# Transposed scores as two products of 64 stationary columns, with TensorE's pair loop unrolled

## The chip, the cores and the metric

The kernel runs on one core of a Trainium2 chip. The metric is device time in microseconds (us). Five engines work side by side and wait for one another with semaphores: TensorE (PE, with its weight loads listed apart as PEld), VectorE (DVE), ScalarE (ACT), GpSimd (POOL) and SyncE (SP), which issues the DMA transfers.

## The reference

Eight graphs of 1024 nodes with 256 features go through four attention layers. The first two have one head. The third and the fourth have eight heads of 32 features; these are the layers of the title:

```python
# third layer (the fourth: other masks, a norm ahead of it, and a feed-forward part behind it)
q = (x @ Wq.T + bq).reshape(b, n, H, DK).transpose(0, 2, 1, 3)   # k and v likewise; H = 8, DK = 32
logits = jnp.einsum('bhqd,bhkd->bhqk', q, k) / np.sqrt(DK)
logits = logits + jnp.log(jnp.clip(adj, ADJ_MIN, None))[:, None, :, :]
attn = jax.nn.softmax(logits, axis=-1)
out = jnp.einsum('bhqk,bhkd->bhqd', attn, v)
out = out.transpose(0, 2, 1, 3).reshape(b, n, d) @ Wo.T + bo
return _layer_norm(x + out, gamma, beta)
```

The mask is a factor on the exponentials, which is what adding its logarithm ahead of the softmax comes to.

## The kernel before

Every engine has a program of its own, written out by hand; nothing schedules it. TensorE, ScalarE, VectorE and GpSimd each take their instructions in the order of the code, and semaphores with running counts (`att(...)` works a count out from graph, layer and head) tie them together. A loop `Fori(1, B)` on each engine goes over the graphs, and the last graph is written out behind it.

A layer of eight heads takes 8 x 8 steps, a head and a tile of 128 keys (T = 8) at a time. In `heads`, heads 0 and 1 are written out, heads 2 to 5 are two turns of an inner loop over pairs of heads (`pe.Fori`, L635), and heads 6 and 7 are written out again. A step of `head` issues on TensorE, in this order:

- **S**, the scores for the maximum (L583, `scores_for_maximum`), of the head two ahead: 128 queries by 1024 keys, two bf16 products of 128 stationary columns and 512 moving columns, into PSUM banks 0 to 3 in turn. VectorE reduces them to a row maximum (L1034). Heads 6 and 7 have no S, as there is no head two ahead.
- **St**, the transposed scores (L570), of the head itself: 128 keys by 1024 queries, again two bf16 products of 128 stationary columns (the 128 keys of the tile, 97 rows deep: the 32 features as high and low parts, and a row for the maximum), into banks 4 and 5. ScalarE takes the exponential of each half (L798) into one of four buffers (`RING`).
- **V**, the products with the values (L604, `with_values`), of the tile three before (`LAG`): `v_head` is 64 columns wide (32 features and 32 columns of ones, which give the sums of the softmax). The two halves of the queries go to partitions 0 to 63 and 64 to 127 of one bank, so that each is a product of 64 stationary columns in its own half of TensorE's array. They are f32, and the trace has two matrix instructions and two weight loads for each f32 product.

Between the exponential and V, the tile is multiplied with the mask, even tiles on VectorE (L1026), odd ones on GpSimd (L1280). At the third tile of a head (`rows_now`), the maxima of the next head are transposed ahead of S (L591, 8 stationary columns); L591 waits until the exponentials of the first two tiles are done (`exp_done`), since it writes into bank 5, and the second half of St waits for ScalarE's copy of those rows (`rows_taken`). In heads 6 and 7 VectorE also inverts sums of the softmax (L1005), multiplies with them (L1207), and in the third layer makes the masks of the fourth (L1016).

VectorE casts the eight maxima of a head to bf16 (L1040) at its end. All other stages (projections L492 and L500, one-headed attention L694, L536, L546, the feed-forward part) lie ahead of and behind these two layers.

Of the kernel before, what the change touches and what calls it, by code (L numbers as in the profile page):

```python
# [25 lines left out]
P = 128  # L26
# [4 lines left out]
HALF = 512  # L31
H = 8
# [3 lines left out]
AUG = 3 * DK + 1  # L36
# [61 lines left out]
def build(nc, a, out):  # L98
    B = out.shape[0]
    with ExitStack() as ctx:  # L100
# [3 lines left out]
        def sem(name):  # L104
            return ctx.enter_context(nc.semaphore(name))


        ps = ctx.enter_context(nc.psum_tensor("ps", [P, 8, HALF], F32))
# [14 lines left out]
        q_aug = region_q[:, :].bitcast(BF16).rearrange("p (h n) -> p h n", h=H)  # L123
        k_aug = region_k[:, :].bitcast(BF16).rearrange("p (h n) -> p h n", h=H)
# [102 lines left out]
        st_done = sem("st_done")  # L227
# [46 lines left out]
        def att(b, layer, h, per, c):  # L274


            pair, k = h
            return (b * (2 * H) + pair * 2) * per + (layer * H + k) * per + c
# [3 lines left out]
        def ahead(head, n=1):  # L282
            pair, k = head
            return pair, k + n
# [6 lines left out]
        def max_rows_in(b, layer, h, i):  # L291

            return att(b, layer, h, 8, -8 * i)

        def number(head):
            pair, k = head
            return pair * 2 + k
# [17 lines left out]
        def wait_all_emptied(eng, b, name, n):  # L315

            na, nd = emptied_before(name, n - 1)
            last_a = UNITS[PLACE[(name, n - 1)]][2] == "A"
            eng.wait_ge(act_emptied, times(b, N_ACT) + na + last_a)
            eng.wait_ge(dve_emptied, times(b, N_DVE) + nd + (not last_a))  # L320
# [121 lines left out]
        def _(pe):  # L442

            pe.wait_ge(setup_in, 16 * len(setup_dmas))
            for c in range(C):
                for o in range(C):
                    nc.tensor.matmul(ps[:, 0, c:c + 1], fcw[:, o, c * P:(c + 1) * P], cols["k_w"][:, o:o + 1],
                                     start=(o == 0), stop=(o == C - 1))
                for o in range(C):
                    nc.tensor.matmul(ps[:, 1, c:c + 1], fcw[:, o, c * P:(c + 1) * P], cols["q_w"][:, o:o + 1],  # L450
                                     start=(o == 0), stop=(o == C - 1))
            pe.wait_ge(setup_dve, 1 + 3 * C)
            for i, key in enumerate(("q_w", "k_w")):
                for o in range(C):
                    nc.tensor.matmul(ps[:, 2 + i, 0:1], bias_rep[:, 0, o, :], cols[key][:, o:o + 1],
                                     start=(o == 0), stop=(o == C - 1))

            for i, key in enumerate(("o2", "o3")):
                for c in range(C):
                    last = nc.tensor.matmul(ps[:, 4 + i, 0:D], bias_rep[:, 1 + i, c, :], w[key][:, c, :],  # L460
                                            start=(c == 0), stop=(c == C - 1))
# [24 lines left out]
            def nodes_by(name, i, lhs, rhs, tiles):  # L486

                bank = 4 + i if name == "ff2" else free_bank(name, i)
                for j in range(2):
                    t = 2 * i + j  # L490
                    for c in range(tiles):
                        last = nc.tensor.matmul(ps[:, bank, j * D:(j + 1) * D], lhs(c, t), rhs[:, c, :],  # L492
                                                start=(c == 0), stop=(c == tiles - 1))
                last.then_inc(ff2_done if name == "ff2" else lin_done, 1)
# [55 lines left out]
            def head(b, layer, h, i, scores_two_ahead, first=False):  # L550


                for t in range(T):
                    rows_now = t == 2 and (scores_two_ahead or i == 0)
                    if rows_now:

                        pe.wait_ge(exp_done, att(b, layer, h, 2 * T, 2 * t))
                        rows_of_maxima(b, layer, ahead(h), 1 - i)
                    if scores_two_ahead:
                        scores_for_maximum(b, layer, ahead(h, 2), t)  # L560
                    if t == 0:
                        pe.wait_ge(max_row_in[i], max_rows_in(b, layer, ahead(h, 2), i))
                    for c in range(2):
                        if c == 1 and rows_now:
                            pe.wait_ge(rows_taken, att(b, layer, ahead(h), 1, 1))
                        if c == 1 and first and t == 0:
                            pe.wait_ge(rows_taken, att(b, layer, h, 1, 1))

                        pe.wait_ge(exp_done, att(b, layer, h, 2 * T, 2 * t + c - 1))
                        nc.tensor.matmul(ps[:, 4 + c, :], k_aug[0:AUG, number(h), t * P:(t + 1) * P],  # L570
                                         q_aug[0:AUG, number(h), c * HALF:(c + 1) * HALF],
                                         start=True, stop=True).then_inc(st_done, 1)
                    if t >= LAG:
                        with_values(b, layer, h, i, t - LAG)
                    elif not first:
                        with_values(b, layer, ahead(h, -1), 1 - i, T - LAG + t)

            def scores_for_maximum(b, layer, h, t, wait=True):

                if wait:  # L580
                    pe.wait_ge(max_done, att(b, layer, h, T, t - 1))
                for c in range(2):
                    last = nc.tensor.matmul(ps[:, 2 * (t % 2) + c, :], q_aug[0:AUG - 1, number(h), t * P:(t + 1) * P],  # L583
                                            k_aug[0:AUG - 1, number(h), c * HALF:(c + 1) * HALF],
                                            start=True, stop=True)
                last.then_inc(nat_done, 1)

            def rows_of_maxima(b, layer, h, i):

                pe.wait_ge(max_cast, att(b, layer, h, 1, 1))  # L590
                nc.tensor.transpose(ps[0:T, 5, 0:P // 2].bitcast(BF16), row_max_bf[i][:, :],  # L591
                                    ident_bf[:, :]).then_inc(rows_done, 1)

            def with_values(b, layer, h, i, t):
                if t in DVE_TILES:
                    pe.wait_ge(masked_dve, att(b, layer, h, len(DVE_TILES), DVE_TILES.index(t) + 1))
                else:
                    pe.wait_ge(masked_pool, att(b, layer, h, len(POOL_TILES), POOL_TILES.index(t) + 1))
                if t == 0:
                    pe.wait_ge(v_ready, att(b, layer, h, 1, 1))  # L600

                    pe.wait_ge(o_out, att(b, layer, h, 1, -1))
                for c in range(2):
                    last = nc.tensor.matmul(ps[64 * c:64 * c + 64, 6 + i, :], v_head[i][:, t, :],  # L604
                                            probs[:, t % RING, c * HALF:(c + 1) * HALF],
                                            start=(t == 0), stop=(t == T - 1))
                last.then_inc(pv_done, 1)

            def head_loaded(b, layer, h):

                pe.wait_ge(aug_loaded[h], b * AUG_COUNT + 16 * AUG_DMAS * (layer + 1))

            def heads(b, layer, v):
                head_loaded(b, layer, 0)
                for t in range(T):

                    scores_for_maximum(b, layer, FIRST, t, t >= 2)
                    if t % 2:
                        nodes_by(v, t // 2, y_tile, w[v], C)
                head_loaded(b, layer, 1)  # L620
                for t in range(T):
                    if t == 2:
                        wait_all_emptied(pe, b, v, 4)
                        rows_of_maxima(b, layer, FIRST, 0)
                    scores_for_maximum(b, layer, ahead(FIRST), t)
                pe.wait_ge(ones_loaded, b * 16 + 16)

                for h in range(2, 4):
                    head_loaded(b, layer, h)
                for h in range(2):  # L630
                    head(b, layer, (0, h), h, True, h == 0)
                for h in range(4, H):
                    head_loaded(b, layer, h)
                pe.sem_inc(passed, 1)
                with pe.Fori(1, H // 2 - 1) as pair:  # L635
                    for i in range(2):
                        head(b, layer, (pair, i), i, True)
                for h in range(H - 2, H):
                    head(b, layer, (0, h), h % 2, False)
                for t in range(T - LAG, T):  # L640
                    with_values(b, layer, (0, H - 1), 1, t)
# [763 lines left out]
```

## Time and profile before

| | |
|---|---|
| time, three runs | 4806.83 us median (4800.89 to 4817.36) |
| span of the profiled execution, its own time | 4813.5 us, in the range of the three runs |
| TensorE busy | 4350.4 us, 90% of the span, in 16536 matrix instructions |
| VectorE, ScalarE, GpSimd busy | 72%, 42%, 39% |
| V (L604) | 4096 instructions, 1131.6 us |
| S (L583) and St (L570) | 2048 instructions each, 658.8 and 655.8 us |
| masks on GpSimd (L1280), on VectorE (L1026) | 512 each, 1305.5 and 772.8 us |
| row maxima (L1034) | 1024, 1212.6 us |

Matrix instructions overlap, and their ends are modelled, so the time of a step is read from the start of one group to the start of the next rather than from busy time. A layer of eight heads comes 16 times (8 graphs, 2 layers), so 0.9 us in each is 14.4 us, 0.3% of the whole.

### The profile page before, as it was taken

What the parts mean: (1) busy time and instruction counts of PE and PEld (TensorE: products, weight loads), DVE (VectorE), ACT (ScalarE), POOL (GpSimd) and SP (SyncE); (2) the same over time, 40 slices, a digit from 0 to 9 for tenths busy, and PEclk for the clock granted to TensorE, in tenths of its full rate; (3) what the DMA queues carried; (4) which work ended last, traced back from release to release, by engine and by line L of the source; (5) the groups of instructions that cost most, each with busy time, mean ns of one, the idle gap of its engine ahead of it and who ended that gap; (6) DMA issues with size and microseconds to landing.
All of it is one profiled execution on the core that took longest, in us unless ns stands there. A gap on an engine that the chain in (4) does not pass through costs nothing.

```text
span 4813.5 us, 60309 instructions
## 1 busy us (share of the span) xinstructions
PE 4350.4 (90%) x16536; PEld 2024.2 (42%) x16536; DVE 3470.6 (72%) x4411; ACT 2036.0 (42%) x3654; POOL 1891.2 (39%) x1064
## 2 busy tenths in 40 slices
PE   7998899988999889998899998998989989899898
PEld 5523265232642336433374333643336432463324
DVE  3798737987379864798648986488854888558893
ACT  3264432544325443354433644235442354423543
POOL 1164601646026450264502645036440364403553
PEclk9999999999999999999999999999999999999999
DMA  3201102011020110201101011010111101111010
GB/s 103 66 18 31 49 19 62 18 31 49 23 59 17 33 47 23 60 16 34 46 28 55 16 34 49 30 53 14 36 47 34 49 14 36 49 35 47 13 36 16
DMA packets 109026, 179.72 MB, mean 37 GB/s; under 512 B 28256, under 2 KB 51040, under 8 KB 108704
## 3 DMA queue, kind: packets, MB, share of 16 engines
q1 hardware_dynamic: 108704, 175.89, 12.7%
q8 instruction: 146, 2.39, 0.2%
q14 instruction: 176, 1.44, 0.1%
HBM read 83.12 MB, written 8.39 MB: 19 GB/s over the span
## 4 chain that ended last, share of the span: by engine, by line
PE 60%; issue 16%; POOL 14%; DVE 7%; ACT 2%; POOLq 0%; DMA 0%; SPq 0%; DVEq 0%; ACTq 0%
PE ps L500 12%; PE ps L604 11%; POOL region_p L1280 9%; PE ps L546 9%; PE ps L492 7%; PE ps L583 6%; PE ps L570 5%; PE ps L694 5%; PE ps L536 2%; DVE row_max L1034 2%; POOL v_head L1274 1%; POOL rstd L1292 1%; DVE region_p L1026 1%; DVE sums_t L1005 1%; POOL y_t L1345 1%
## 5 line engine op out<-in xcount | busy, mean ns | idle before, releaser
L1280 POOL TENSOR_TENSOR region_p<-region_p,mask 128x1024 f32<-128x1024 f32 x512 | 1305.5, 2551 | 728.9 <-ACT region_p L798 728.8
L798 ACT ACTIVATE region_p<-ps 128x512 f32<-128x512 f32 x2048 | 1111.5, 595 | 905.0 <-PE ps L570 903.3
L1034 DVE TENSOR_REDUCE row_max<-ps 128x1 f32<-128x1024 f32 x1024 | 1212.6, 1213 | 42.3 <-PE ps L583 41.1
L604 PE MATMUL ps<-region_p,v_head 128*64 128x512 f32 x4096 | 1131.6, 634 | 73.9 <-POOL region_p L1280 29.7
L1026 DVE TENSOR_TENSOR region_p<-region_p,mask 128x1024 f32<-128x1024 f32 x512 | 772.8, 1512 | 63.5 <-ACT region_p L798 62.9
L583 PE MATMUL ps<-region_k,region_q 96*128 (+1 forms) x2048 | 658.8, 411 | 58.4 <-DVE row_max L1034 53.9
L570 PE MATMUL ps<-region_q,region_k 97*128 (+1 forms) x2048 | 655.8, 400 | 4.0 <-ACT region_p L798 1.1
L1292 POOL TENSOR_TENSOR rstd<-var_eps,minus_half 128x2 f32<-128x2 f32 (+1 forms) x160 | 117.9, 737 | 930.9 <-DVE var_eps L986 930.9
L546 PE MATMUL ps<-values,region_k 128*128 128x256 f32 x2048 | 470.8, 384 | 0.0
L583 PEld LDWEIGHTS ps<-region_k,region_q 96*128 (+1 forms) x2048 | 130.0, 99 | 723.5 <-issue 462.1
L604 PEld LDWEIGHTS ps<-region_p,v_head 128*64 128x64 f32 x4096 | 208.4, 138 | 518.6 <-issue 400.8
L546 PEld LDWEIGHTS ps<-values,region_k 128*128 128x128 f32 x2048 | 386.8, 194 | 49.3
L570 PEld LDWEIGHTS ps<-region_q,region_k 97*128 (+1 forms) x2048 | 197.5, 100 | 434.8 <-ACT region_p L798 207.3
L1274 POOL COPY v_head<-values 128x256 f32 (+1 forms) x128 | 146.6, 1145 | 497.9 <-ACT values L759 497.9
L1311 POOL TENSOR_SCALAR region_p<-mask 128x1024 f32<-128x1024 f32 x64 | 85.2, 1331 | 494.2 <-PE ps L536 472.4
L500 PE MATMUL ps<-y_t,w_q 128*128 128x512 f32 x384 | 208.9, 690 | 65.3 <-ACT y_t L763 19.5
L1005 DVE RECIPROCAL sums_t<-sums_t 128x256 f32<-128x256 f32 (+1 forms) x96 | 216.3, 2267 | 68.6 <-DMA sums_t<-o_raw 68.6
L500 PE MATMUL ps<-y_t,wf 128*128 128x512 f32 x512 | 243.0, 636 | 21.4 <-ACT y_t L763 14.6
L694 PE MATMUL ps<-region_q 128*128 128x512 f32 x512 | 229.7, 594 | 6.4 <-DVE values L1124 6.4
L864 ACT ACTIVATE region_p<-region_p,neg_top 128x1024 f32<-128x1024 f32 x64 | 73.5, 1149 | 341.5 <-DVE neg_top L1140 341.5
L536 PE MATMUL ps<-ident,region_p 128*128 128x128 f32 x1024 | 145.5, 288 | 58.7 <-ACT region_k L780 28.2
L500 PE MATMUL ps<-y_t,w_k 128*128 128x512 f32 x384 | 188.8, 634 | 0.0
(132 smaller groups left out, 4465.4 us busy)
## 6 DMA issues: line engine op xcount, KB each, us to landing
mask<-in_adj SPq DMA_DIRECT2D x64, 512.0 KB, 7.4
mask<-in_adj_t SPq DMA_DIRECT2D x64, 512.0 KB, 3.3
y_t<-o_raw SPq DMA_DIRECT2D x256, 64.0 KB, 2.0
sums_t<-o_raw SPq DMA_DIRECT2D x256, 64.0 KB, 2.0
region_q<-region_p SPq DMA_DIRECT2D x192, 64.0 KB, 2.0
region_k<-region_p SPq DMA_DIRECT2D x192, 64.0 KB, 2.0
region_q<-sums_t SPq DMA_DIRECT2D x192, 64.0 KB, 2.0
region_k<-sums_t SPq DMA_DIRECT2D x192, 64.0 KB, 2.0
```

What stands on the lines that cost most here:

```text
L492: last = nc.tensor.matmul(ps[:, bank, j * D:(j + 1) * D], lhs(c, t), rhs[:, c, :], start=(c == 0), stop=(c == tiles - 1))
L500: last = nc.tensor.matmul(ps[:, bank, :], weight[:, c, m * P:(m + 1) * P], y_t[:, c, half * HALF:(half + 1) * HALF], start=(c == 0), stop= ...
L546: last = nc.tensor.matmul(ps[:, 6 + (t - 1) % 2, 0:D], probs_t[:, (t - 1) % 2, k, :], (values0, values)[layer][:, k, :], start=(k == 0), s ...
L570: nc.tensor.matmul(ps[:, 4 + c, :], k_aug[0:AUG, number(h), t * P:(t + 1) * P], q_aug[0:AUG, number(h), c * HALF:(c + 1) * HALF], start=Tr ...
L583: last = nc.tensor.matmul(ps[:, 2 * (t % 2) + c, :], q_aug[0:AUG - 1, number(h), t * P:(t + 1) * P], k_aug[0:AUG - 1, number(h), c * HALF: ...
L604: last = nc.tensor.matmul(ps[64 * c:64 * c + 64, 6 + i, :], v_head[i][:, t, :], probs[:, t % RING, c * HALF:(c + 1) * HALF], start=(t == 0 ...
L694: last = nc.tensor.matmul(ps[:, 2 * (t % 2) + n, :], q_t[:, c, t * P:(t + 1) * P], k_t[:, c, n * HALF:(n + 1) * HALF], start=(c == 0), sto ...
L798: nc.scalar.activation(probs[:, t % RING, c * HALF:(c + 1) * HALF], ps[:, 4 + c, :], ACT.Exp, scale=DK ** -0.5).then_inc(exp_done, 1)
L1005: return nc.vector.reciprocal(sums_t[:, g, cut], sums_t[:, g, cut])
L1026: nc.vector.tensor_tensor(p, p, mask[:, t, :], ALU.mult).then_inc(masked_dve, 1)
L1034: nc.vector.tensor_reduce(row_max[i][:, t:t + 1], flat[:, (t % 2) * N:(t % 2 + 1) * N], AX.X, ALU.max)\
L1280: nc.gpsimd.tensor_tensor(p, p, mask[:, t, :], ALU.mult).then_inc(masked_pool, 1)
```

## The change

Each of the two St products of a step becomes two of 64 stationary columns: keys 0 to 63 of the tile go to partitions 0 to 63 of the bank, keys 64 to 127 to partitions 64 to 127. Both read the same 512 moving columns. The semaphore for ScalarE is raised by the second. TensorE's inner loop over pairs of heads is a Python loop now, so that its two turns are written out; the loops of the other engines stay.

```diff
                         pe.wait_ge(exp_done, att(b, layer, h, 2 * T, 2 * t + c - 1))
-                        nc.tensor.matmul(ps[:, 4 + c, :], k_aug[0:AUG, number(h), t * P:(t + 1) * P],
-                                         q_aug[0:AUG, number(h), c * HALF:(c + 1) * HALF],
-                                         start=True, stop=True).then_inc(st_done, 1)
+                        for m in range(2):
+                            last = nc.tensor.matmul(ps[64 * m:64 * m + 64, 4 + c, :],
+                                                    k_aug[0:AUG, number(h), t * P + 64 * m:t * P + 64 * m + 64],
+                                                    q_aug[0:AUG, number(h), c * HALF:(c + 1) * HALF],
+                                                    start=True, stop=True)
+                        last.then_inc(st_done, 1)
...
-                with pe.Fori(1, H // 2 - 1) as pair:
+                for pair in range(1, H // 2 - 1):
                     for i in range(2):
                         head(b, layer, (pair, i), i, True)
```

TensorE's rows of one step of a head in the loop (its second tile) stand as follows before. S is L583, St is L570, V is L604; "128x512" is the output, 128 partitions by 512 columns, and an f32 product is one row here.

```order
L583 ISA [waits max_done]
L583 MATMUL ps<-region_k,region_q 128x512 x2
L569 REGISTER_ALU
L570 ISA [waits exp_done]
L570 MATMUL ps<-region_q,region_k 128x512
L569 REGISTER_ALU
L570 MATMUL ps<-region_q,region_k 128x512 [waits exp_done]
L604 MATMUL ps<-region_p,v_head 64x512 [waits masked_dve]
L604 MATMUL ps<-region_p,v_head 64x512
```

The same step of the changed kernel, where S is L586, St is L571 and V is L607:

```order
L586 MATMUL ps<-region_k,region_q 128x512 [waits max_done]
L586 MATMUL ps<-region_k,region_q 128x512
L569 REGISTER_ALU
L571 MATMUL ps<-region_q,region_k 64x512 [waits exp_done]
L571 MATMUL ps<-region_q,region_k 64x512
L569 REGISTER_ALU
L571 MATMUL ps<-region_q,region_k 64x512 [waits exp_done]
L571 MATMUL ps<-region_q,region_k 64x512
L607 MATMUL ps<-region_p,v_head 64x512 [waits masked_dve]
L607 MATMUL ps<-region_p,v_head 64x512
```

St has moved from the kind of S (128 columns) to the kind of V (64 columns): a step still changes kind twice, now ahead of St instead of behind it. The waits are the same.

A step of head 6, without S, before:

```order
L569 REGISTER_ALU
L570 MATMUL ps<-region_q,region_k 128x512 [waits exp_done]
L569 REGISTER_ALU
L570 MATMUL ps<-region_q,region_k 128x512 [waits exp_done]
L596 REGISTER_ALU
L604 MATMUL ps<-region_p,v_head 64x512 [waits masked_dve]
L604 MATMUL ps<-region_p,v_head 64x512
```

And in the changed kernel:

```order
L569 REGISTER_ALU
L571 MATMUL ps<-region_q,region_k 64x512 [waits exp_done]
L571 MATMUL ps<-region_q,region_k 64x512
L569 REGISTER_ALU
L571 MATMUL ps<-region_q,region_k 64x512 [waits exp_done]
L571 MATMUL ps<-region_q,region_k 64x512
L599 REGISTER_ALU
L607 MATMUL ps<-region_p,v_head 64x512 [waits masked_dve]
L607 MATMUL ps<-region_p,v_head 64x512
```

Here all products are of the 64-column kind now, and no change of kind is left. In the first three tiles of head 0, which have S and St but no V, it is the other way round: there was one kind, and now there are two.

## Rows read from the trace of the kernel before

**Rows 1.** Page, part 1: busy time, share of the span and instructions of each engine.
```profile
PE 4350.4 (90%) x16536; PEld 2024.2 (42%) x16536; DVE 3470.6 (72%) x4411; ACT 2036.0 (42%) x3654; POOL 1891.2 (39%) x1064
```
**Rows 2.** Stretches, graph 1: length, busy by engine, PEclk (share granted), DMA, GB/s.
```profile
220.00:230.00 10.00, 9.00 (x23) 2.34 (x23) 8.64 (x9) 4.60 (x9) 3.06 (x2) 0.53 0.33 80
230.00:316.94 86.94, 86.41 (x350) 22.16 (x350) 84.75 (x69) 50.31 (x96) 60.35 (x28) 1.00 0.06 16
...
547.00:554.00 7.00, 6.38 (x15) 1.15 (x16) 5.00 (x3) 1.97 (x4) 2.69 (x1) 0.52 0.15 37
```
**Rows 3.** Timeline of PE in head 2: start, time from first to last, line, tiles.
```profile
854.37 1.08 PE L604 MATMUL ps<-region_p,v_head 128*64 128x512 f32 x4
855.55 0.22 PE L591 MATMUL ps<-ident_bf,row_max_bf 128*8 128x128 bf16 x1
855.77 0.60 PE L583 MATMUL ps<-region_k,region_q 96*128 x2
856.21 0.60 PE L570 MATMUL ps<-region_q,region_k 97*128 x2
856.73 1.08 PE L604 MATMUL ps<-region_p,v_head 128*64 128x512 f32 x4
857.74 0.60 PE L583 MATMUL ps<-region_k,region_q 96*128 x2
```
**Rows 4.** Timeline of ACT in head 2: exponentials of the second tile.
```profile
854.34 1.09 ACT L798 ACTIVATE region_p<-ps 128x512 f32<-128x512 f32 x2 [0.89 <-PE ps L570]
```
**Rows 5.** Lines L570, L583, L604: duration of one in ns, min/median/max; first and last start.
```profile
L570 PEld LDWEIGHTS ps<-region_q,region_k x2048: 94/98/152, 220.6 to 4723.6; 97*128 97x128 bf16 x94, 97*128 x93
...
L583 PE MATMUL ps<-region_k,region_q x2048: 377/387/635, 199.5 to 4692.6; 96*128 96x512 bf16 x94, 96*128 x93
...
L604 PEld LDWEIGHTS ps<-region_p,v_head x4096: 132/136/232, 228.4 to 4727.6; 128*64 128x64 f32 x196
L604 PE MATMUL ps<-region_p,v_head x4096: 592/643/1117, 228.4 to 4728.0; 128*64 128x512 f32 x196
```
**Rows 6.** Timeline of PE at the end of head 7: V of three tiles in a row.
```profile
556.61 2.79 PE L604 MATMUL ps<-region_p,v_head 128*64 128x512 f32 x12
```
**Rows 7.** Timeline of PE where the inner loop turns, from head 3 to head 4.
```profile
882.90 1.08 PE L604 MATMUL ps<-region_p,v_head 128*64 128x512 f32 x4
883.91 0.60 PE L583 MATMUL ps<-region_k,region_q 96*128 x2
```
**Rows 8.** Timeline of PE in head 6.
```profile
327.25 0.60 PE L570 MATMUL ps<-region_q,region_k 97*128 97x512 bf16 x2
327.78 1.08 PE L604 MATMUL ps<-region_p,v_head 128*64 128x512 f32 x4
328.80 0.60 PE L570 MATMUL ps<-region_q,region_k 97*128 97x512 bf16 x2
```
**Rows 9.** Line L1040, the cast of the maxima: duration in ns, min/median/max.
```profile
L1040 DVE CAST row_max_bf<-row_max x128: 170/1734/1739, 211.8 to 4695.1; 128x8 bf16<-128x8 f32 x128
```
**Rows 10.** Timeline of POOL and DVE in head 7 of the fourth layer: masks.
```profile
540.03 9.66 POOL L1280 TENSOR_TENSOR region_p<-region_p,mask 128x1024 f32<-128x1024 f32 x3 [0.22 <-ACT region_p L798]
...
544.12 6.65 DVE L1026 TENSOR_TENSOR region_p<-region_p,mask 128x1024 f32<-128x1024 f32 x2
```
**Rows 11.** Timeline of PE in head 0.
```profile
226.59 1.06 PE L583 MATMUL ps<-region_k,region_q 96*128 96x512 bf16 x2
227.44 1.06 PE L570 MATMUL ps<-region_q,region_k 97*128 97x512 bf16 x2
228.44 1.56 PE L604 MATMUL ps<-region_p,v_head 128*64 128x512 f32 x4
```
**Rows 12.** Timeline of PE in head 7 of the fourth layer.
```profile
547.62 1.97 PE L604 MATMUL ps<-region_p,v_head 128*64 128x512 f32 x4 [2.46 <-DVE region_p L1026]
549.52 1.03 PE L570 MATMUL ps<-region_q,region_k 97*128 97x512 bf16 x2
550.49 1.98 PE L604 MATMUL ps<-region_p,v_head 128*64 128x512 f32 x4
```

## Prediction

> **What bounds the kernel now.** The page comes first: TensorE is busy for 90% of the span, VectorE for 72% [rows 1]. The stretches of one layer of eight heads then show where. From the fourth step of head 0 to the end of head 5 (230 to 316.94 us) TensorE is busy for 86.41 of 86.94 us at full granted clock, but VectorE for 84.75 as well; head 0 before that (220 to 230) has a granted clock of 0.53, that is mostly the lower level, 1.2 GHz; and so has a part of head 7 (547 to 554) [rows 2]. So busy shares alone don't say which engine sets the pace, and the timeline and the durations have to.
>
> The timeline of TensorE has a fixed beat: S to St 0.44 us (855.77 to 856.21), St to V 0.52, V to the next S 1.01, in sum 1.97 to 1.98 [rows 3]. No wait stands in it. VectorE's full time is partly waiting: the cast of eight maxima takes 170 ns once and 1734 in the median [rows 9]. Eight columns can't need that; GpSimd's masks run meanwhile, so I read it as VectorE held up until GpSimd's operation ends. That slack of some 1.5 us a head makes TensorE the bound there.
>
> What is in the beat? Where V follows V, twelve matrix instructions take 2.79 us [rows 6], four take 1.08 [rows 3], so four more cost (2.79 - 1.08) / 2 = 0.855. V before S costs 1.01, 0.155 more. Of that, some 0.05 is the first weight load in the open: V's instructions last 592 ns at least and 643 in the median [rows 5]. The other 0.10 is the change of kind from 64 to 128 columns. Two bf16 products cost 0.43 to 0.44 (S to St); St before V costs 0.52, so the change from 128 to 64 is 0.09. A step thus pays 0.09 + 0.10 + 0.05, about 0.25 us, for two changes of kind. The four instructions of V in 0.855 us also show that the two halves of the array work side by side: an f32 half-product of 512 columns alone would have to take 0.21 for four to fit one after the other, which is the time of a bf16 one.
>
> **Part 1, steps with S.** There are 5 such steps in head 0 from its fourth tile on and 40 in heads 1 to 5, 45 in a layer, 720 in all. St is now of V's kind, so the change to 64 columns comes ahead of St instead of behind it, and the change back stays. If the pairs of halves run side by side, the step is S 0.44 + change 0.09 + St 0.43 + its first load in the open x + V 0.855 + change back 0.10 = 1.915 + x. V's first load is no longer in the open, since it lies under St. The unknown x is bounded by rows: S's load after a change costs 0.01 (387 against 377 ns), V's costs 0.05 [rows 5]. These go with how long a load lasts: 98 ns for 128 bf16 columns, 136 for 64 f32 columns. I take 0.05, the row of the same kind and the same number of columns, so 1.965, which is the old beat within its rounding: 0 us in all. With 0.01 it is -0.04 x 720 = -29 us.
>
> The Trainium skill, "TensorEngine Tiling (Array Packing)", Restrictions, says that column tiling turns the fast weight load off. By that the new loads lose what makes St's old ones quick, x is 0.05 and the sum below stands at +10; with the quick load kept it would be -19. The trace agrees in so far as the split V loads are slower for half the columns (136 against 98 ns), but those are f32.
>
> The upper bound is that the loads don't hide. Each pair now has 0.216 us (half of 0.43) to cover two loads of about 0.13, where V's have 0.43. If the second pair of St and V's first each wait 0.05 too, the step is 0.10 longer: +72 us. If the halves don't run side by side at all, St takes twice its 0.43: +0.43 x 720 = +310.
>
> **Part 2, the transposed maxima.** L591 waits for the exponentials of a head's second tile: these end at 854.34 + 1.09 = 855.43 [rows 4], and L591 comes at 855.55, 1.18 after V where S would come after 1.01 [rows 3]. So this wait ends last there. The change of kind ahead of St puts the first exponential 0.09 later, and the second follows it. Everything behind L591 (S, St, V) moves along. That is 5 heads (1 to 5) x 16 layers x 0.09 = +7 us; 0 if ScalarE catches up, 11 if the second half comes 0.14 later.
>
> **Part 3, head 0.** Its first three tiles have S and St but no V, so TensorE never changed kind there and now does so twice a tile. It runs at the lower clock [rows 2]: S to St takes 0.85 with no change, St to V 1.00, so a change costs 0.15 [rows 11]. TensorE is the chain there but for the exponentials ahead of L591. Three tiles x 0.30, less the first change, which falls in a wait, make 0.75; x 16 = +12 us. At full clock it would be 0.5, +8.
>
> **Part 4, heads 6 and 7.** A step takes 1.55 us (327.25 to 328.80) [rows 8] and loses both changes: 0.25 saved, 16 x 16 x 0.25 = 64 us if TensorE set the end. I don't believe that it does: VectorE and GpSimd hold each other up there, three masks of GpSimd taking 9.66 us and two of VectorE 6.65 beside them [rows 10], 3.2 and 3.3 each, where the means of all (the table's times over 512) are 2.55 and 1.51. What is left is the end of the fourth layer, where TensorE waited 2.46 us for a mask and then is the chain at the lower clock for two steps (V to St 1.90, St to V 0.97 [rows 12], against 1.71 and 0.855 without changes): 0.3 in each of those, 0.25 in the two steps behind them, 1.1 us x 8 = -9. Bounds 0 and -64.
>
> **Part 5, the loop.** Where it turned, V to S takes 1.01 (882.90 to 883.91) [rows 7], as elsewhere: the branch lies under TensorE's queued work, and I put unrolling at 0. St's 2048 more products and loads go through the same sequencer, 0.43 us for eight instead of four; what they cost if that is too fast is the +72 of part 1.
>
> **Sum:** 0 + 7 + 12 - 9 = +10 us. The profiled execution spans 4813.5 us, which is 0.14% over the median of the runs and within them; added to the median of 4806.8 this gives 4817. About 0.3% (14 us) is what a measurement of this kernel can tell from no change.
>
> **Rivals.**
> - *Faster.* x is 0.01 and the sum -19: 4788. For it: bf16 loads last 98 ns even with twice the columns. Against: the only split loads in the trace take 136. Or TensorE's saving in heads 6 and 7 counts in full, 4760 or so; against it stand the masks of rows 10. Chances 0.20 and 0.05.
> - *Slower: loads don't hide* under pairs of 0.216 us. +72 and the rest, 4889. It decides from 0.02 us a step on (720 x 0.02 = 14). For it: no load of this kind had so little cover. Against: the loads of a pair take only some 0.13. Chance 0.18.
> - *Slower: masks collide* in heads 6 and 7. A TensorE that runs ahead lets GpSimd's masks follow one another without a gap, and VectorE, which gets its turn behind each, takes 3.3 us for a mask instead of the mean 1.5 [rows 10]. Four in head 6: +7.2 us a layer, +115, 4932. Chance 0.08.
> - *The halves run one after the other*: 5127. Against it stands V's 0.855. Chance 0.07.
>
> **Chances and range.** My forecast, no change that can be told, has 0.42, with a range of its own of 4795 to 4830. Faster has 0.25, slower 0.33. The range 4775 to 4895 leaves out 4760, 4932 and 5127, together 0.20.
>
> **What would show it.** In heads 1 to 5: S to St 0.53, St to V 0.43 to 0.48, V to S 0.96, the beat 1.93 to 1.98. St's weight loads: near 130 ns or under 100. L591 1.2 to 1.3 us after V. The first tiles of head 0 0.3 us longer each. Heads 6 and 7: steps of 1.3 to 1.4 us until a mask holds V up, and the end of the third layer where it was. St to V near 0.86 would show halves in turn. What would make me wrong is above all the price of a pair of bf16 halves, which no row shows.

## The result and the profile after

The changed kernel takes 4795.08 us (median of 16 runs, 4786.93 to 4802.67), the kernel before in the same comparison 4808.6 us (16 runs, 4796.08 to 4822.5). The ratio is 0.9972, 95% interval 0.9964 to 0.9981: it is faster by 0.28%, some 13.5 us. The forecast was +10 us, with "no change that can be told" as the likeliest case. The time lies in the range given, but the sign is the other one, and the terms of the sum missed by more than their total shows (see the account below). The profiled execution after spans 4790.8 us.

Busy shares say nothing of it, as TensorE has 90% still (part 1 of the page after, to be read beside [rows 1]; the new products show in the count):

```profile
PE 4295.0 (90%) x18584; PEld 2059.6 (43%) x18584; DVE 3470.1 (72%) x4411; ACT 2032.5 (42%) x3654; POOL 1916.9 (40%) x1064
```

The beat does. The timeline of TensorE in head 3 after (start, time from first to last, line, tiles; S is L586, St L571, V L607, the transposed maxima L594), against [rows 3]:

```profile
867.67 1.03 PE L607 MATMUL ps<-region_p,v_head 128*64 128x512 f32 x4
868.63 0.60 PE L586 MATMUL ps<-region_k,region_q 96*128 96x512 bf16 x2
869.16 0.62 PE L571 MATMUL ps<-region_q,region_k 97*64 97x512 bf16 x4
869.62 1.03 PE L607 MATMUL ps<-region_p,v_head 128*64 128x512 f32 x4
870.90 0.22 PE L594 MATMUL ps<-ident_bf,row_max_bf 128*8 128x128 bf16 x1 [0.26 <-ACT region_p L801]
```

S to St is 0.53 now (it was 0.44), St to V 0.46 (0.52), V to S 0.96 (1.01): 1.95 a step where it was 1.98. Four products of 64 columns take the time of two of 128, so the halves of the array do work side by side for bf16 as well. L594 comes 1.28 after V where L591 came after 1.18, and its row names the exponentials as what it waited for.

The durations of the lines after (ns, min/median/max), against [rows 5]:

```profile
L571 PEld LDWEIGHTS ps<-region_q,region_k x4096: 106/106/178, 221.5 to 4700.9; 97*64 97x64 bf16 x196
...
L607 PEld LDWEIGHTS ps<-region_p,v_head x4096: 132/137/231, 229.0 to 4705.4; 128*64 128x64 f32 x196
L607 PE MATMUL ps<-region_p,v_head x4096: 590/593/1061, 229.4 to 4705.8; 128*64 128x512 f32 x196
```

A load of St takes 106 ns, between the 98 of 128 bf16 columns and the 136 of 64 f32 columns. V's instructions have a median of 593 ns instead of 643: their first load no longer lies in the open. St's does instead: in heads 2 to 5 the first two of its four instructions last 403 ns in the median, the other two 379.

To see where the time went, I took from each trace the first start of St in heads 0, 1 and 6, and of the last output product (L509) of a layer, for all 16 layers. The table has the mean time between them in us, so 1 us in it is 16 us of the whole. The last column is the stretch from the last output product of a fourth layer to the first S of the next graph; there are seven of it, so 1 us in it is 7 us. The kernels below "after" are the experiments.

```
                 first S   head 0   heads     head 6 to last   from there to
                 to St              1 to 5    output product   the next graph
before           21.21     17.46    80.65     50.97            217.93
after            21.33     18.71    79.71     49.95            216.35
e1_unroll        21.19     17.61    80.32     50.76            217.13
e3_head0         21.21     17.68    79.72     50.73            215.20
e4_last_heads    21.19     17.84    80.20     50.15            214.29
e6_not_last      21.33     18.70    79.79     50.22            217.78
e5_all64         22.23     16.42    74.38     50.56            216.41
e7_lead128       21.23     16.18    74.37     50.86            214.75
```

After minus before, times 16: heads 1 to 5 -15 us, head 0 +20, head 6 to the last output product -16, the lead +2, together -9. Heads 1 to 5 and head 0 are steady between kernels with the same St in them. Head 6 to the last output product is not: with the same St there, e6_not_last differs from the kernel before by 0.75, and the five kernels with the split (49.95 to 50.86) overlap the three without it (50.22 to 50.97). So its -16 can't be told from no change.

Of the 22.7 us between the two profiled executions, 11 lie in the last column, in stages that hold no instruction of the change. That column goes with the split of heads 6 and 7 all the same: it is 217.13 to 217.93 in the three kernels without it and 214.29 to 216.41 in the five with it, one execution of each. Its length goes with the granted clock. The stretch behind graph 2 in the kernel before (columns as in [rows 2], the granted clock is the third number from the end):

```profile
1174.73:1394.05 219.32, 202.60 (x786) 137.63 (x784) 101.68 (x240) 66.20 (x100) 27.60 (x24) 0.95 0.10 32
```

And in e4_last_heads, which splits St in heads 6 and 7 alone:

```profile
1167.34:1381.74 214.40, 197.80 (x786) 134.43 (x784) 100.84 (x237) 65.70 (x99) 28.38 (x24) 0.98 0.10 33
```

### The profile page after: what moved, and what is told of

Read it like the earlier page. It is cut to its first block, busy times and chain, and to the rows that moved or that the text cites. A ratio compares the mean times of both kernels' runs of the same rounds, so it can differ in the third digit from the quotient of the medians.

```text
span 4790.8 us, 62881 instructions
## 1 busy us (share of the span) xinstructions
PE 4295.0 (90%) x18584; PEld 2059.6 (43%) x18584; DVE 3470.1 (72%) x4411; ACT 2032.5 (42%) x3654; POOL 1916.9 (40%) x1064
## 4 chain that ended last, share of the span: by engine, by line
PE 55%; issue 18%; POOL 14%; DVE 9%; ACT 2%; POOLq 0%; DMA 0%; SPq 0%; DVEq 0%; ACTq 0%
PE ps L500 12%; POOL region_p L1283 9%; PE ps L546 9%; PE ps L492 8%; PE ps L607 7%; PE ps L586 6%; PE ps L571 5%; PE ps L697 5%; PE ps L536 2%; DVE region_p L1029 2%; DVE row_max L1037 2%; DVE sums_t L1008 1%; POOL v_head L1277 1%; POOL rstd L1295 1%; ACT region_p L801 1%
## 5 line engine op out<-in xcount | busy, mean ns | idle before, releaser
L1283 POOL TENSOR_TENSOR region_p<-region_p,mask 128x1024 f32<-128x1024 f32 x512 | 1332.5, 2606 | 685.3 <-ACT region_p L801 684.8
L607 PE MATMUL ps<-region_p,v_head 128*64 128x512 f32 x4096 | 1082.3, 609 | 88.7 <-DVE region_p L1029 48.7
L586 PE MATMUL ps<-region_k,region_q 96*128 96x512 bf16 x2048 | 660.2, 411 | 60.7 <-DVE row_max L1037 57.0
L571 PE MATMUL ps<-region_q,region_k 97*64 97x512 bf16 x4096 | 689.8, 410 | 3.2 <-ACT region_p L801 1.5
L586 PEld LDWEIGHTS ps<-region_k,region_q 96*128 96x128 bf16 x2048 | 124.7, 98 | 732.0 <-issue 349.3
L607 PEld LDWEIGHTS ps<-region_p,v_head 128*64 128x64 f32 x4096 | 286.6, 140 | 301.1 <-POOL region_p L1283 76.1
L571 PEld LDWEIGHTS ps<-region_q,region_k 97*64 97x64 bf16 x4096 | 170.3, 111 | 570.6 <-ACT region_p L801 456.6
L509 PE MATMUL ps<-w_o,y_t 128*128 128x256 f32 x512 | 136.2, 429 | 59.4 <-POOL y_t L1348 59.4
```

The costliest lines, as they stand in the source:

```text
L571: last = nc.tensor.matmul(ps[64 * m:64 * m + 64, 4 + c, :], k_aug[0:AUG, number(h), t * P + 64 * m:t * P + 64 * m + 64], q_aug[0:AUG, numb ...
L1283: nc.gpsimd.tensor_tensor(p, p, mask[:, t, :], ALU.mult).then_inc(masked_pool, 1)
```

## The experiments

Theory A was that only the places count at which TensorE changes its kind of product (64 or 128 stationary columns), with the weight load that lies open behind a change. Against it stood the unrolled loop (B), VectorE and GpSimd as the bound of heads 6 and 7 (C), and others named with each run. All times are against the kernel before on the same chip.

**e1_unroll.**

```diff
-                with pe.Fori(1, H // 2 - 1) as pair:
+                for pair in range(1, H // 2 - 1):
```

> TensorE's inner loop written out, St left at 128 columns. Theory A (the gain comes from where TensorE changes its kind of product, and the unrolling does nothing): a ratio to the kernel before of 0.999 to 1.001, the beat of heads 1 to 5 at 1.98 us, V to S at the turn of the old loop 1.01 us as before. Rival B (the written-out loop saves the time): 0.997, and the saving would lie in heads 2 to 5 alone.

Measured 4805.21 us (11 runs), ratio 1.0002 (0.9993 to 1.0011). Unrolling isn't the gain. It does one thing that the trace can show: in the turns of the loop, L591 to S took 0.22 (855.55 to 855.77 in [rows 3]); written out it takes 0.15, as this timeline of TensorE in head 2 of e1_unroll shows:

```profile
852.87 1.08 PE L604 MATMUL ps<-region_p,v_head 128*64 128x512 f32 x4
854.05 0.22 PE L591 MATMUL ps<-ident_bf,row_max_bf 128*8 128x128 bf16 x1
854.20 0.61 PE L583 MATMUL ps<-region_k,region_q 96*128 96x512 bf16 x2
```

That is 0.07 x 4 heads x 16 = 4.5 us, which the table has too (80.65 to 80.32, -5 us), and which is too little for the runs to tell from no change. The split with the loop kept was not tried.

**e3_head0**: the changed kernel, with St at 128 columns where no V follows.

```diff
-                        for m in range(2):
-                            last = nc.tensor.matmul(ps[64 * m:64 * m + 64, 4 + c, :],
+                        n = 64 if t >= LAG or not first else P
+                        for m in range(0, P, n):
+                            last = nc.tensor.matmul(ps[m:m + n, 4 + c, :],
```

> The changed kernel, but with St at 128 columns in the first three tiles of head 0, where no V follows. Theory A: the extra changes of kind at the lower clock are what makes head 0 1.25 us longer a layer, so head 0 returns from 18.7 to 17.2 to 17.5 us and the whole is 15 to 25 us faster than the changed kernel, a ratio of 0.992 to 0.994 to the kernel before. Rival D (head 0 is longer because the split products themselves take longer at the lower clock, or because the exponentials behind them come later): head 0 gets back less than half of it, and the ratio is 0.995 to 0.997.

Measured 4773.83 us (5 runs), ratio 0.9941 (0.9927 to 0.9954); the changed kernel had 0.9972, so some 15 us less, and head 0 is 17.68 us instead of 18.71. Most of what head 0 lost came back (1.03 of 1.25 us), so rival D, with less than half of it, is out; theory A had put the head at 17.2 to 17.5, a little too low. The timeline of TensorE in head 0 of a later layer says how the loss came about. After (the step of the fourth tile and the S behind it; against [rows 11], where V spans 1.56):

```profile
822.71 1.03 PE L586 MATMUL ps<-region_k,region_q 96*128 96x512 bf16 x2
823.67 1.06 PE L571 MATMUL ps<-region_q,region_k 97*64 97x512 bf16 x4
824.53 1.92 PE L607 MATMUL ps<-region_p,v_head 128*64 128x512 f32 x4
826.38 0.95 PE L586 MATMUL ps<-region_k,region_q 96*128 96x512 bf16 x2
```

And e3_head0 at the same place (S L587, St L572, V L608):

```profile
813.01 1.06 PE L572 MATMUL ps<-region_q,region_k 97*128 97x512 bf16 x2
813.86 1.06 PE L587 MATMUL ps<-region_k,region_q 96*128 96x512 bf16 x2
814.85 1.06 PE L572 MATMUL ps<-region_q,region_k 97*64 97x512 bf16 x4
815.71 1.92 PE L608 MATMUL ps<-region_p,v_head 128*64 128x512 f32 x4
```

With the change of kind, S to St takes 0.96 at the lower clock (822.71 to 823.67), without it 0.85 as in [rows 11]; e3_head0 has 0.85 from St to S without a change (813.01 to 813.86) and 0.99 from S to St with one (813.86 to 814.85). From the first St of a layer to the second it is 1.96 instead of 1.71, a price of 0.25 where 0.30 was forecast. The rest of head 0's loss after goes with the clock: V lasts 1.92 us and S behind it 0.95, both still at the lower level, 1.2 GHz, where V of [rows 11] was partly at the upper one. The stretch after shows 0.50 granted to 827:

```profile
816.62:824.50 7.88, 6.97 (x24) 1.44 (x25) 5.99 (x7) 3.66 (x8) 2.34 (x1) 0.50 0.35 85
824.50:827.00 2.50, 2.50 (x8) 0.36 (x4) 1.45 (x2) 0.94 (x2) 1.48 (x1) 0.50 0.00 0
```

In e3_head0 V lasts 1.92 too, so there the clock rose late as well in this layer, without the split ahead of it. That the split is what makes it late is therefore not shown.

**e4_last_heads**: St split in heads 6 and 7 alone.

```diff
-                        for m in range(2):
+                        n = 64 if not scores_two_ahead else P
+                        for m in range(0, P, n):
```

> St split in heads 6 and 7 alone, 128 columns elsewhere. Theory A: head 6 takes 11.7 us instead of 12.9 as in the changed kernel, and after what the end of the layer gives back some 0.6 to 1.2 us a layer stay, a ratio of 0.996 to 0.998. Rival C (VectorE and GpSimd set the end of a layer, as the prediction had it): head 6 is shorter, but from the start of head 6 to the last output product nothing is won, a ratio of 0.999 to 1.001.

Measured 4784.26 us (6 runs), ratio 0.9962 (0.9949 to 0.9975). So rival C, my own reading of heads 6 and 7, is refuted as to the whole: splitting St there wins 18 us. Where they are won is another matter. In the profiled execution, one of the two fastest of the six, head 6 to the last output product has -13 us against the kernel before, which is within the spread of that column, heads 1 to 5 have -7 and head 0 +6, and the stages from there to the next graph have -25 without an edited instruction in them. So as to the end of the layer itself rival C is not refuted.

What differs in all runs is the granted clock. Its mean is 0.941 in these six, 0.936 in the eleven of e1_unroll and 0.938 in the sixteen of the kernel before. e1_unroll is the same kernel without the split. Twice what is missing to 1, times the span, is the time at the lower level: 566 us a run instead of 613. At that level a step takes about twice as long (S to St 0.85 in [rows 11], 0.44 in [rows 3]), so the difference of 47 us is worth some 23 us by this estimate, and 21 were measured (4805.21 to 4784.26). So by these figures the split of heads 6 and 7 wins by the clock rather than by the steps that it shortens, and for the larger part in the stages behind. That is read from means, not from an experiment on the clock, and what in heads 6 and 7 moves the clock is not shown.

**e6_not_last**: the other half, `n = 64 if scores_two_ahead else P`.

> The other half of the split in heads 6 and 7 alone: St split in heads 0 to 5, 128 columns in heads 6 and 7. If the parts simply add (theory A), heads 1 to 5 are some 0.7 us a layer shorter, head 0 some 1.2 us longer and head 6 as before, so the kernel is within 0.2% of the kernel before, ratio 0.999 to 1.002: the whole gain of the changed kernel is that of heads 6 and 7. If the beat of heads 1 to 5 carries the gain (rival F), 0.996 to 0.998.

Measured 4802.41 us (11 runs), ratio 1.0000 (0.9991 to 1.0009). The beat of heads 1 to 5 wins 14 us, head 0 loses 20, and nothing that can be told is left, so rival F is out. The whole gain of the change comes from the split in heads 6 and 7, although 75% of the split products lie in the others.

**e8_v_first**: the changed kernel with V ahead of St, but for a head's fourth step.

```diff
+                    if t != LAG:
+                        values_now()
                     if t == 0:
                         pe.wait_ge(max_row_in[i], max_rows_in(b, layer, ahead(h, 2), i))
...
-                    if t >= LAG:
-                        with_values(b, layer, h, i, t - LAG)
-                    elif not first:
-                        with_values(b, layer, ahead(h, -1), 1 - i, T - LAG + t)
+                    if t == LAG:
+                        values_now()
```

> The changed kernel with V ahead of St in every step but a head's fourth. The kinds and the number of changes stay; only the load that lies open behind the change is V's again (f32, 64 columns) instead of St's (bf16, 64 columns). If the load in the open is what made the beat of heads 1 to 5 0.027 us shorter (0.024 open for St against 0.05 for V), the beat returns to 1.975 to 1.985 us in the steps without the transposed maxima. If the change to 64 columns is itself cheaper ahead of bf16, or St simply streams better, it stays at 1.95 to 1.96. The third step of each head gets 0.5 to 1 us longer in either case, because the exponentials that the transposed maxima wait for come that much later; so the whole is slower than the changed kernel.

One run, 4938.68 us. Each of heads 1 to 5 is some 1.4 us longer than after, as the third step waits for later exponentials; 0.5 to 1 us had been expected for it. The steps without that wait are what it was made for (TensorE, S L592, V L613, St L579):

```profile
858.40 0.60 PE L592 MATMUL ps<-region_k,region_q 96*128 96x512 bf16 x2
858.94 1.08 PE L613 MATMUL ps<-region_p,v_head 128*64 128x512 f32 x4
859.85 0.60 PE L579 MATMUL ps<-region_q,region_k 97*64 97x512 bf16 x4
860.38 0.60 PE L592 MATMUL ps<-region_k,region_q 96*128 96x512 bf16 x2
```

1.98 again. S to V is 0.54, as S to St was, so the change itself costs the same ahead of f32 and bf16; V to St is 0.91, 0.055 over the 0.855 of V among its kind, where St to V after was 0.46, 0.03 over 0.43. The load in the open is thus the difference, 0.055 for V's and 0.03 for St's. The durations agree: V's first two instructions last 643 ns again, and the first two of St's 381 where they lasted 403.

**e5_all64**: S split as well, so that a step has one kind.

```diff
-                    last = nc.tensor.matmul(ps[:, 2 * (t % 2) + c, :], q_aug[0:AUG - 1, number(h), t * P:(t + 1) * P],
-                                            k_aug[0:AUG - 1, number(h), c * HALF:(c + 1) * HALF],
-                                            start=True, stop=True)
+                    for m in range(0, P, 64):
+                        last = nc.tensor.matmul(ps[m:m + 64, 2 * (t % 2) + c, :],
+                                                q_aug[0:AUG - 1, number(h), t * P + m:t * P + m + 64],
+                                                k_aug[0:AUG - 1, number(h), c * HALF:(c + 1) * HALF],
+                                                start=True, stop=True)
```

> S is split in two of 64 columns as St is, so that a step of a head has one kind of product and no change. Theory A: both changes and the open loads go, TensorE needs four pairs of 0.216 and V's 0.86, 1.72 us a step. VectorE then is the bound: eight maxima of 1.21, four masks of 1.21 to 1.5 and the cast make 14.7 to 15.9 us a head where it is 16.08 now. So heads 1 to 5 get 0.2 to 1.4 us shorter each, head 0 returns to 17.5 us or less, and the ratio to the kernel before is 0.975 to 0.99. Rival E (a change of kind costs nothing of its own, and the 0.09 is only a load in the open): the beat stays at 1.90 to 1.95 us with TensorE as the bound, ratio 0.993 to 0.997.

Measured 4696.86 us (5 runs), ratio 0.9786 (0.9773 to 0.98). Heads 1 to 5 take 74.38 / 5 = 14.9 us each instead of the changed kernel's 15.9, and head 0 16.42. Rival E is out: changes of kind cost time of their own.

**e7_lead128**: e5_all64, but with S of heads 0 and 1, which stands among the 128-column products of the value projection, at 128.

```diff
-                    scores_for_maximum(b, layer, FIRST, t, t >= 2)
+                    scores_for_maximum(b, layer, FIRST, t, t >= 2, P)
...
-                    scores_for_maximum(b, layer, ahead(FIRST), t)
+                    scores_for_maximum(b, layer, ahead(FIRST), t, n=P)
```

> All products of a head's steps at 64 columns as in the last run but one, but the scores for the maximum of heads 0 and 1, which stand among the projections of the values ahead of head 0, stay at 128. Theory A: these were 1.0 us a layer longer with 64 columns, since each neighbour is of the 128 kind and each change costs; they return to 21.2 us from the first S to the first St, and the ratio to the kernel before is 0.973 to 0.977. Rival G (VectorE sets the pace there, and the 1.0 us has another cause): 0.978 to 0.979.

Measured 4671.92 us (5 runs), ratio 0.9728 (0.9715 to 0.9742): the fastest of all, 2.7% under the kernel before and faster than the changed one. The lead is back at 21.23, so rival G is out; that is 16 us of the 25 between the two kernels, and 12 lie in the last column of the table. TensorE's timeline in head 3 (S L587, St L571, V L609), and an S of head 4:

```profile
855.11 0.60 PE L587 MATMUL ps<-region_k,region_q 96*64 96x512 bf16 x4
855.55 0.60 PE L571 MATMUL ps<-region_q,region_k 97*64 97x512 bf16 x4
855.98 1.02 PE L609 MATMUL ps<-region_p,v_head 128*64 128x512 f32 x4
856.84 0.60 PE L587 MATMUL ps<-region_k,region_q 96*64 96x512 bf16 x4
...
866.60 0.62 PE L587 MATMUL ps<-region_k,region_q 96*64 96x512 bf16 x4 [0.27 <-DVE row_max L1039]
```

The step is 1.73 us, where theory A had 1.72 from 4 x 0.216 + 0.86. Now S waits for VectorE's maxima in some steps (the last row). The stretch of heads 1 to 5 has VectorE busy for 73.86 of 74.00 us, TensorE for 71.37, and a head takes 14.9 us where eight steps of 1.73 make 13.8. So the bound begins to pass to VectorE:

```profile
818.00:892.00 74.00, 71.37 (x481) 27.51 (x477) 73.86 (x65) 47.07 (x90) 56.83 (x26) 1.00 0.08 19
```

## Why the prediction was wrong, point by point

The sum had 0 + 7 for heads 1 to 5 and the steps like theirs, 12 for head 0 and -9 for heads 6 and 7. Measured are -14, +20 and -18 (e6_not_last by the table, e4_last_heads by its runs), together -12, in which the 5 us of unrolling may stand twice; the whole is -13.5. Two steps failed. In part 1 the first load of St in the open was priced too high; with that alone put right, the sum has its sign turned. In part 4 the granted clock was held as it was before. That the total missed by no more is partly luck, as head 0 was 8 us dearer than forecast and so hid part of both.

**Part 1, the step with S: mechanism right, the size of x wrong, and this turned the sign.** The halves run side by side, the change to 64 columns moved ahead of St at 0.09 (S to St 0.44 to 0.53), V's open load went. But x, the first load of St in the open, is 0.03 and not the 0.05 that I took from V; e8_v_first shows it by putting V's load back in that place. Over 720 steps the 0.02 are 14 us. I had also put 1.965 against 1.97 to 1.98 down as 0, which by itself is 4 to 11 us. The nearest row was the wrong one in one respect: I matched the columns and the kind, but in the three rows that there are now the price goes with how long a load takes, and St's split load takes 106 ns, nearer to the 98 of the unsplit bf16 load than to V's 136. So the Trainium skill's rule that column tiling turns the fast load off ("TensorEngine Tiling (Array Packing)", Restrictions) fits a trace in which half the columns take a little longer to load (106 against 98 ns), but it doesn't make the split bf16 load cost what V's f32 load does.

**Part 2, the transposed maxima: right.** V to L594 grew by 0.10 where 0.09 was forecast. The whole step grew by 0.13 against e1_unroll (2.29 to 2.42 from St to St, the mean of heads 1 to 5), so +10 us rather than +7, within the bounds given. Parts 1 and 2 together measured -14 us (heads 1 to 5 of e6_not_last, 79.79 against 80.65) where the sum had +7; some 5 of the difference is unrolling, which I put at 0.

**Part 3, head 0: the price of the changes right, the clock left out.** The steps grew by 0.25, 0.14 (3.13 instead of 2.99 between the second and the third St) and 0.25, 0.64 in all against 0.75 forecast. Head 0 lost 20 us in all layers, not 12: the fourth step and part of the fifth still ran at the lower clock, as the rows of e3_head0's comparison show for one layer. That TensorE's granted clock would rise later was in no term.

**Part 4, heads 6 and 7: half the saving, as the clock was held fixed.** I had -9 us, because VectorE and GpSimd hold each other up; measured are -18 by the runs of e4_last_heads, -13.5 from e6_not_last (1.0000) to the changed kernel (0.9972). TensorE's steps did shrink as computed (after, a step of head 6, against [rows 8]):

```profile
1127.08 0.60 PE L571 MATMUL ps<-region_q,region_k 97*64 97x512 bf16 x4
1127.51 1.02 PE L607 MATMUL ps<-region_p,v_head 128*64 128x512 f32 x4
1128.37 0.68 PE L571 MATMUL ps<-region_q,region_k 97*64 97x512 bf16 x4
```

1.29 instead of 1.55. And GpSimd's masks did close up in head 6, as one rival had it. GpSimd's timeline there, after:

```profile
1122.62 2.36 POOL L1283 TENSOR_TENSOR region_p<-region_p,mask 128x1024 f32<-128x1024 f32 x1 [1.55 <-ACT region_p L801]
1125.36 2.99 POOL L1283 TENSOR_TENSOR region_p<-region_p,mask 128x1024 f32<-128x1024 f32 x1 [0.38 <-ACT region_p L801]
1128.66 2.99 POOL L1283 TENSOR_TENSOR region_p<-region_p,mask 128x1024 f32<-128x1024 f32 x1 [0.31 <-ACT region_p L801]
1131.61 1.39 POOL L1277 COPY v_head<-values 128x256 f32<-128x256 f32 x1
```

Before, the same layer of the first graph:

```profile
527.13 2.35 POOL L1280 TENSOR_TENSOR region_p<-region_p,mask 128x1024 f32<-128x1024 f32 x1 [1.60 <-ACT region_p L798]
530.23 2.62 POOL L1280 TENSOR_TENSOR region_p<-region_p,mask 128x1024 f32<-128x1024 f32 x1 [0.74 <-ACT region_p L798]
533.77 2.38 POOL L1280 TENSOR_TENSOR region_p<-region_p,mask 128x1024 f32<-128x1024 f32 x1 [0.92 <-ACT region_p L798]
536.09 1.40 POOL L1274 COPY v_head<-values 128x256 f32<-128x256 f32 x1
```

From the first of these masks to the copy it is 8.99 us after and 8.96 before (8.97 to 9.00 and 8.96 to 9.01 over all 16 layers): earlier exponentials took GpSimd's waits away, and its masks became longer by as much. That far my reading held. What it missed came behind. The busy time in a stretch of head 7 of the fourth layer of graph 2, after (against 547 to 554 of graph 1 in [rows 2]; V below against [rows 12]):

```profile
1143.00:1150.00 7.00, 6.61 (x36) 2.27 (x38) 5.55 (x3) 4.20 (x8) 4.95 (x2) 1.00 0.14 33
```

And the first and the last V of that end of the layer in TensorE's timeline after:

```profile
1143.04 1.08 PE L607 MATMUL ps<-region_p,v_head 128*64 128x512 f32 x4 [2.86 <-DVE region_p L1029]
...
1152.99 1.08 PE L607 MATMUL ps<-region_p,v_head 128*64 128x512 f32 x4 [1.11 <-POOL region_p L1283]
```

Here TensorE has the full clock (1.00, where the stretch before had 0.52), so V lasts 1.08 us instead of 1.97. From this V to the last of the layer it is 9.95 us, where it was 12.53 (547.62 to 560.15). Of the 2.58 us, 1.1 were forecast, for the changes of kind; the rest goes with the clock. But the split doesn't bring the full clock there by itself: e4_last_heads has the same products and the same wait at this place, and V behind it is at the lower level.

```profile
1138.07 1.98 PE L608 MATMUL ps<-region_p,v_head 128*64 128x512 f32 x4 [2.85 <-DVE region_p L1030]
```

In the changed kernel, part of the gain is given back at once: the output products now meet the lower clock for longer. The stretches between the start of GpSimd's normalization and the last output product of the fourth layer in graph 2, before (columns as above):

```profile
1164.00:1169.00 5.00, 1.12 (x3) 0.94 (x4) 5.00 (x2) 0.00 (x0) 1.26 (x1) 0.57 1.01 406
1169.00:1174.72 5.72, 5.72 (x22) 4.81 (x21) 4.16 (x13) 0.63 (x2) 2.16 (x3) 0.78 0.82 332
```

The same place after:

```profile
1159.00:1164.00 5.00, 0.58 (x1) 0.50 (x2) 5.00 (x2) 0.00 (x0) 1.26 (x1) 0.50 0.97 369
1164.00:1170.95 6.95, 6.95 (x23) 5.74 (x22) 5.11 (x16) 1.09 (x2) 2.16 (x3) 0.68 0.79 319
```

The clock is 0.57 and 0.78 before, 0.50 and 0.68 after. I had put the third layer at 0; what it moved by (51.64 to 50.93 from head 6 to the last output product) is no more than e6_not_last has without any change there (50.84). So the gain by the split in heads 6 and 7 is shown by e4_last_heads and e6_not_last. In the traces its place is mostly not heads 6 and 7 but the stages behind them, by the granted clock, for which the sum had no term. Why the clock is higher there stays open.

**Part 5, the loop: right within the measurement** (1.0002), with 0.07 us in each of four heads of a layer in favour.

**The rivals.** The full saving of heads 6 and 7 (-64) is out, at -18. Loads that don't hide, and halves in turn, are excluded by the beat of 1.95. GpSimd's masks closed up, without the price given for it: +0.0 us to the copy instead of 7.2 a layer, and VectorE's masks in head 6 took 1.55 us in the mean (1.68 before), not 3.3. "Faster" with a quick load was nearest: 4788 with x = 0.01. Its number is near by chance in part, as x was 0.03 and the rest came from heads 6 and 7.

## What to carry to other kernels

Count how often a stream of products changes its kind of stationary tile, price a change from the trace by starts (here 0.09 to 0.10 us each at the upper clock, and a load in the open behind it), and bring neighbours to one kind, down to the last product of the repeated step: half of that (St alone, with S left at the other kind) won 0.3%, the whole of it 2.7%. Leave products among neighbours of the other kind as they are (e3_head0 won 16 us in head 0 by that, e7_lead128 16 in the lead). Where a kernel ends its stages in waits of TensorE, the sum needs a range for the clock, in the stages behind as well: splitting St in two heads made a stretch that holds no instruction of theirs 3 us shorter a graph here (217.13 in e1_unroll, 214.29 in e4_last_heads).

## What the runs showed of the hardware that was not expected

- Two bf16 products of 64 columns in the two halves of the array, 512 columns each, take the time of one of 128 columns: four S, four St and V's four instructions in 1.73 us.
- A 64-column bf16 load takes 106 ns, a 128-column one 98; the part of the first load behind a change of kind that lies open was 0.03 us for 64 bf16, 0.01 for 128 bf16 and 0.055 for 64 f32 columns.
- The price of a change was the same ahead of f32 and bf16 (0.53 and 0.54 from S on).
- A short wait was followed by the lower clock before (2.46 us, then 0.52 granted), by the full clock after (2.86 us, then 1.00), and by the lower level again in e4_last_heads (2.85 us, then V of 1.98 us): its length doesn't tell which.
- Stages that no edit touched took 219.3 us of a graph at a granted clock of 0.95 and 214.4 at 0.98, and the mean clock of a kernel's runs (0.936 to 0.941) goes with a difference of 21 us.
